# Layer norm ahead of the feed-forward moved into the cross-attention stage of a decoder layer

## The edit

The layer norm is done in cross-attention on `xout` while that is in SBUF: statistics in unit 3 of the next batch, root in unit 4, normalising in unit 5, the largest absolute value in unit 7 (for the last batch all at the end). The stage `normalise_and_first_weights` is gone. The gate stage prepares all twelve gate weights itself, and its loops start five steps earlier, at n = -5. A mask tile is replaced by a broadcast of the identity.

```diff
-        PIECES = [... [("km", 2), ("kv", 3), ("qt", 0), ("kv", 4), ("km", 3), None],
-                  [("kv", 5), ("km", 4), ("km", 5), ("kr", 0), ("qt", 1), ("kr", 1)],
-                  [("ks", 0), ("ks", 1), ("wo", 2), ("ks", 2), ("qt", 2), None],
-                  ...
-                  [("qt", 4), ("wo", 3), None, ("qt", 5), None, None]]
+        PIECES = [... [("km", 2), ("kv", 3), ("qt", 0), ("kv", 4), ("km", 3), None, ("ns", 0), None],
+                  [("kv", 5), ("km", 4), ("km", 5), ("kr", 0), ("qt", 1), ("kr", 1), ("nr", 0), None],
+                  [("ks", 0), ("ks", 1), ("wo", 2), ("ks", 2), ("qt", 2), None, ("nn", 0), None],
+                  ...
+                  [("qt", 4), ("wo", 3), ("np", 0), ("qt", 5), None, None, None, None]]
-        ORDER = ("m0 a5 s0 l0 p0 s1 m1 w3 w4 w5 a1 p1 m2 s2 p2 s3 a2 z0 m3 n0 s4 a3 p3 s5 a4 x "
-                 "p4 w0 w1 w2 p5").split()
-        DVE_ORDER = "m0 l0 m1 p0 m2 p1 m3 p2 x n0 p3 p4 p5".split()
+        ORDER = ("m0 a5 s0 l0 p0 p6 s1 m1 w3 w4 w5 a1 p1 m2 s2 p2 s3 a2 z0 m3 n0 s4 a3 p3 s5 a4 x "
+                 "p4 w0 w1 w2 p5 p7").split()
+        DVE_ORDER = "m0 l0 m1 p0 m2 p1 m3 p2 x n0 p6 p3 p4 p5".split()
...
+            def store_normal(b):                       # SyncE, unit 5
+                sp.wait_ge(n_done, at(b, 1, 1))
+                sp.dma_start(xn_v[b], normal[:, :, :]).then_inc(n_out, 16)
...
+            def normal_root(b, _):                     # ScalarE, "nr"
+                act.wait_ge(n_var_done, at(b, 1, 1))
+                own.done(act.activation(n_root[:, :], n_var[:, :], ACT.Ln))
+                act.activation(n_root[:, :], n_root[:, :], ACT.Exp, scale=-0.5).then_inc(n_root_done, 1)
+
+            def normalise(b, _):                       # ScalarE, "nn"
+                act.wait_ge(n_refined, at(b, 1, 1))
+                wait(act, n_peaked, at(b, 1, 0))
+                wait(act, n_out, at(b, 16, 0))
+                for q in range(NQ):
+                    m = act.activation(normal[:, q, :], xout[:, q, :], ACT.Identity, bias=n_offset[:, q:q + 1],
+                                       scale=n_root[:, q:q + 1])
+                m.then_inc(n_done, 1)
...
-                                  piece_bank[...][0:4, 0:2 * SEQ], own_tile[:, :, :].rearrange("p s t -> p (s t)"),
+                                  ident[0:4, 0:4, None].broadcast_to([4, 4, TQ]), ALU.mult).then_inc(shift_done, 1)
...
+            def statistics(b, _):                      # VectorE, "ns"
+                dve.wait_ge(wo_read, at(b, 4, 4))
+                wait(dve, n_refined, at(b, 1, 0))
+                for q in range(NQ):
+                    m = dve.bn_stats(n_stats[:, q, :], xout[:, q, :])
+                own.done(m)
+                for q in range(NQ):
+                    m = dve.bn_aggr(n_moments[:, q, :], n_stats[:, q, :])
+                own.done(m)
+                dve.tensor_scalar(n_var[:, :], n_moments[:, :, 1], LN_EPS, None, ALU.add).then_inc(n_var_done, 1)
+
+            def refine_normal(b, _):                   # VectorE, "nr"
+                dve.wait_ge(n_root_done, at(b, 1, 1))
+                refine_root(dve, own, n_root[:, :], n_var[:, :], n_newton[:, :])
+                dve.scalar_tensor_tensor(n_offset[:, :], n_moments[:, :, 0], -1.0, n_root[:, :], ALU.mult, ALU.mult).then_inc(n_refined, 1)
+
+            def normal_peak(b, _):                     # VectorE, "np"
+                dve.wait_ge(n_done, at(b, 1, 1))
+                own.done(dve.tensor_reduce(n_peak[:, :], normal[:, :, :], AX.X, ALU.max, apply_absolute_value=True))
+                dve.tensor_tensor(peak_x[0:TQ, :], peak_x[0:TQ, :], n_peak[:, :], ALU.max).then_inc(n_peaked, 1)
...
-    NW = 3 * FT - FIRST
+    NW = 3 * FT
+    AHEAD = 5
...
     def tile_at(n, phase):
+        if n < 0:
+            t = n + AHEAD + 1 - phase
+            return t if 0 <= t < CTILES else None
...
-    WSTART = [w - 1 if w < UP else 9 + 3 * (w - UP) for w in range(NW)]
+    WSTART = [w - AHEAD if w < UP else 9 + 3 * (w - UP) for w in range(NW)]
...
-            for t in range(CTILES):
+            for t in range(2):                         # TensorE
                 turn_x(t)
-            for n in range(NS):
-                product(n)
+            for n in range(-AHEAD, NS):
+                if n >= 0:
+                    product(n)
...
-            unit_scale(own, dve, s, 0, (None, 1.0), s.s_x, s.r_x)
-            for t in range(CTILES):                    # VectorE
-                quantise_x(t)
-                low(t)
-            for w in weights_at(-1, 0):
-                scales(w)
-            for n in range(LAST):
+            for n in range(-AHEAD, LAST):
...
+                    if n == -AHEAD:
+                        dve.wait_ge(x_whole, 1)
+                        unit_scale(own, dve, s, 0, (None, 1.0), s.s_x, s.r_x)
...
         with semaphores(nc) as sem:
-            normalise_and_first_weights(nc, arena, ident, sem, x2, xn_dram, w_gate, wg, s)
-        with semaphores(nc) as sem:
-            gate_then_up(nc, arena, ident, sem, xn_dram, ...)
+            gate_then_up(nc, arena, ident, sem, xn, peak_x, ...)
```

More of the change, by code:

```diff
@@ L969, with cross_attention @@
 KVW = KVH * XD
[L972 removed]
+def cross_attention(nc, ident, ctx_t, qn, x1, wkv_t, wo_t, norm_w, x2, xn, peak_x, NB=BATCH):
     q_v = qn.rearrange("b (q p) (h d) -> b p q h d", p=TQ, d=XD)
@@ L986, in cross_attention @@
     x2_v = x2.rearrange("b (q p) d -> b p q d", p=TQ)
+    xn_v = xn.rearrange("b (q p) d -> b p q d", p=TQ)
     with semaphores(nc) as new_semaphore, ExitStack() as ctx:
@@ L1030, in cross_attention @@
         xout = sb("xout", [TQ, NQ, D])
+        normal = sb("normal", [TQ, NQ, D])
+        n_stats = sb("n_stats", [TQ, NQ, 6])
+        n_moments = sb("n_moments", [TQ, NQ, 2])
+        n_var, n_root, n_newton, n_offset, n_peak = [sb(f"n_{name}", [TQ, NQ]) for name in ("var", "root", "newton", "offset", "peak")]
         max_bank = ctx.enter_context(nc.psum_tensor("b_max", [P, 1024], F32))
@@ L1055, in cross_attention @@
         wo_done, wo_read = sem("wo_done"), sem("wo_read")
+        n_var_done, n_root_done, n_refined = sem("n_var_done"), sem("n_root_done"), sem("n_refined")
+        n_done, n_peaked, n_out = sem("n_done"), sem("n_peaked"), sem("n_out")
         own_dve, own_act = sem("own_dve"), sem("own_act")
         U = 8
-        PIECES = [[("kt", 3), ("kt", 4), ("kt", 5), ("sv", 1), ("kv", 0), None],
[7 rows of a table removed]
+        PIECES = [[("kt", 3), ("kt", 4), ("kt", 5), ("sv", 1), ("kv", 0), None, None, None],
[7 rows of a table added]
         def next_batch(kind, n):
@@ L1108, in walk @@
                         continue
-                    if kind == "wo" and n < 2:
+                    if kind in ("ns", "nr", "nn", "np") or (kind == "wo" and n < 2):
                         if back:
-                            do["wo"](b - 1, n)
+                            do[kind](b - 1, n)
                     elif not next_batch(kind, n):
@@ L1191, in slot @@
                     store(b - 1)
+                if u == 5 and back:
+                    store_normal(b - 1)
                 if u == 3:
@@ L1214, in front0, with last @@
                     load_q(0, n)
-            steps(sp, front0, slot, lambda: store(NB - 1))
+            def last():
+                store(NB - 1)
+                store_normal(NB - 1)
+            steps(sp, front0, slot, last)
             sp.wait_ge(x2_out, 16 * NB)
+            sp.wait_ge(n_out, 16 * NB)
         @block.tensor
@@ L1405, in split_values @@
                 act.activation(v[:, :, 2 * half:2 * half + 2, :], kv[:, :, 1, 2 * half:2 * half + 2, :], ACT.Copy).then_inc(v_done, 1)
-            do = {"s": exponent, "n": reciprocals, "l": high_attn, "kv": keys_values, "kr": key_root,
+            def normal_root(b, _):
[10 more added lines that the diff above has]
+                m.then_inc(n_done, 1)
+            do = {"nr": normal_root, "nn": normalise, "s": exponent, "n": reciprocals, "l": high_attn, "kv": keys_values, "kr": key_root,
                   "kt": high_k, "qt": high_q, "sv": split_values}
@@ L1424, in last @@
                 high_attn(NB - 1, U - 1, 0)
+                normal_root(NB - 1, 0)
+                normalise(NB - 1, 0)
             act.preload_act_table_set("natural_log_exp_and_others")
@@ L1503, in residual @@
                     wait(dve, x2_out, at(b, 16, 0))
+                    wait(dve, n_done, at(b, 1, 0))
                 if half == 1:
@@ L1507, in residual @@
                 dve.tensor_tensor(xout[:, q, :], bank[0:TQ, 0:D], before[:, q, :], ALU.add).then_inc(wo_read, 1)
-            do = {"m": maximum, "x": shift, "n": quotients, "l": low_attn, "wo": residual, "km": mean_squares,
+            def statistics(b, _):
[10 more added lines that the diff above has]
+                dve.wait_ge(n_root_done, at(b, 1, 1))
+                dve.wait_ge(n_var_done, at(b, 1, 1))
```

(141 more changed lines are left out.)

21 lines of the change are left out of this document (8 added, 13 removed), and 8 rows, old and new, of the table PIECES.

## The program it belongs to

```python
def _layernorm(x, axis=-1, eps=1e-05):
    m = jnp.mean(x, axis=axis, keepdims=True)
    v = jnp.var(x, axis=axis, keepdims=True)
    return (x - m) / jnp.sqrt(v + eps)

def act_qdq(x):                        # one scale for the whole tensor
    qmax = 2.0 ** (ACT_BITS - 1) - 1.0
    scale = jnp.maximum(jnp.max(jnp.abs(x)) / qmax, 1e-12)
    return jnp.clip(jnp.round(x / scale), -qmax - 1.0, qmax) * scale

def _L0_ffn_ref(x, w_gate, w_up, w_down):
    x = act_qdq(x)
    up = act_qdq(x @ lpbq_dequant(w_up).T)      # 4-bit weights in blocks of 32
    gate = act_qdq(x @ lpbq_dequant(w_gate).T)
    sig = fixed_qdq_u16(jax.nn.sigmoid(gate))
    gate = act_qdq(gate * sig)
    o = act_qdq(gate * up)
    return o @ lpbq_dequant(w_down).T

x = x + self_attention(_layernorm(x), ...)
x = x + cross_attention(ctx_1024, _layernorm(x), ...)
x = x + _L0_ffn_ref(_layernorm(x), w_gate, w_up, w_down)
```

## Where the time went without the edit

| | |
|---|---|
| profiled execution, its own time | 3659.77 us |
| its span in the profile | 3658.1 us |
| PE busy | 3158.5 us (86%) |
| DVE busy | 2487.0 us (68%) |
| ACT busy | 1947.7 us (53%) |
| POOL busy | 1300.9 us (36%) |
| last cross-attention residual begins | 2689.41 us |

### Profiler output for the unedited kernel

The page is one execution under the profiler, slowest core; times in us unless marked ns, Lnnn a source line. Parts: engine busy times, 40 slices in busy tenths (PEclk is TensorE's granted clock), DMA queues, the critical chain, the costliest instruction groups (busy, mean ns, idle before and its releaser), DMA issues. The chain is left out here.

```text
span 3658.1 us, 58020 instructions
## 1 busy us (share of the span) xinstructions
PE 3158.5 (86%) x17440; PEld 2310.9 (63%) x17440; DVE 2487.0 (68%) x4317; ACT 1947.7 (53%) x4469; POOL 1300.9 (36%) x1166
## 2 busy tenths in 40 slices
PE   6999999789489999999999999999936999980699
PEld 4777777567356666666666666666525887760487
DVE  7888888467466666666666666666766666778753
ACT  4677777545344545544455454444433335767763
POOL 3333333224255555555555555555521110000000
PEclk9999999889799999999999999999967999995899
DMA  1111111033311111111111111111034455879774
GB/s 62 42 31 31 31 40 32 26 115 126 98 43 40 45 44 32 47 31 44 39 44 46 32 45 41 35 47 39 16 144 160 141 176 195 282 256 388 259 258 149
DMA packets 289061, 342.91 MB, mean 94 GB/s; under 512 B 137760, under 2 KB 162336, under 8 KB 287776
## 3 DMA queue, kind: packets, MB, share of 16 engines
q1 hardware_dynamic: 284608, 320.40, 27.6%
q0 software_dynamic: 4320, 20.97, 1.5%
HBM read 228.04 MB, written 113.25 MB: 93 GB/s over the span
## 5 line engine op out<-in xcount | busy, mean ns | idle before, releaser
L1562 POOL TENSOR_TENSOR b_summed<-b_summed,b_expo 125x448 f32<-125x448 f32 x512 | 605.7, 1183 | 389.8 <-ACT b_expo L1388 366.8
L1476 DVE TENSOR_REDUCE b_neg_max<-b_max 112x1 fp32r<-112x750 f32 x512 | 480.1, 938 | 385.0 <-PE b_max L1279 383.0
L1388 ACT ACTIVATE b_expo<-b_score 125x448 f32<-125x448 f32 x768 | 404.8, 541 | 524.0 <-PE b_score L1299 514.4
L1279 PE MATMUL b_max<-b_k_split,b_q_twice 128*112 128x512 f32 (+1 forms) x1024 | 299.8, 374 | 78.4 <-DVE b_neg_max L1476 78.1
L1313 PE MATMUL b_pv<-b_expo,b_v 125*64 125x224 f32 x3072 | 348.0, 362 | 0.0
L1299 PE MATMUL b_score<-b_q_twice,b_k_split 128*125 128x448 f32 x768 | 296.6, 386 | 28.4 <-ACT b_expo L1388 28.3
L703 POOL TENSOR_TENSOR a_prob<-a_prob,a_inv_total 112x448 f32<-112x448 f32 (+1 forms) x128 | 164.6, 1307 | 348.9 <-DVE a_inv_total L629 348.9
L1279 PEld LDWEIGHTS b_max<-b_k_split,b_q_twice 128*112 128x112 f32 x1024 | 146.6, 176 | 222.4 <-DVE b_neg_max L1476 152.7
L1299 PE MATMUL b_score<-b_q_max,b_k_max 128*125 128x448 f32 x768 | 281.5, 367 | 0.0
L1313 PEld LDWEIGHTS b_pv<-b_expo,b_v 125*64 125x64 f32 x3072 | 198.4, 136 | 114.7 <-issue 49.4
L67 PE MATMUL d_prod<-f_wd_high,f_d_ot_high 128*128 128x512 f32 x336 | 132.8, 395 | 139.2 <-DVE f_d_ot_low L2387 139.2
(11 more groups left out here) (304 smaller groups left out, 8649.2 us busy)
## 6 DMA issues: line engine op xcount, KB each, us to landing
b_q<-qn SPq DMA_DIRECT2D x512, 56.0 KB, 2.0
b_craw<-in_ctx_t_dram SPq DMA_DIRECT2D x96, 250.0 KB, 2.7
gate<-f_g_out SPq DMA_DIRECT2D x84, 256.0 KB, 2.0
f_g_in<-gate SPq DMA_DIRECT2D x42, 512.0 KB, 4.0
up<-f_g_out SPq DMA_DIRECT2D x84, 256.0 KB, 2.2
f_o_u<-up SPq DMA_DIRECT2D x42, 512.0 KB, 9.1
f_d_p<-gated SPq DMA_DIRECT2D x72, 256.0 KB, 4.4
f_d_u<-up SPq DMA_DIRECT2D x72, 256.0 KB, 4.7
```

Of the source, the lines that this page charges most:

```text
L1279: m = pe.matmul(max_bank[0:TQ, c0:c1], q_twice[:, h, q * TQ:(q + 1) * TQ], k_split[:, j, c0:c1], start=True, stop=True)
L1388: act.activation(expo[place(u, t)][:, :], score_bank[t % 2][0:CW, 0:2 * SEQ], ACT.Exp).then_inc(exp_done, 1)
L1476: dve.tensor_reduce(neg_max[:, s:s + 1], max_bank[0:TQ, 0:CTX], AX.X, ALU.max, negate=True).then_inc(max_done, 1)
L1562: pool.tensor_tensor(summed[u % 2][:, :], first_[:, :], second[:, :], ALU.add).then_inc(summed_done, 1)
```

## Forecast, written ahead of the run

It took TensorE to bound cross-attention, and everything between the last residual and first gate product to lie on the path that sets the end. 3659.4 - 50 (tail) + 10 (cross-attention) = 3619 us, range 3606 to 3635 us.

## On the chip

Change in run time: +1.5%.

| | before | after |
|---|---|---|
| time, median | 3659.36 us (3657.23 to 3662.52, 4 runs) | 3715.2 us (3712.55 to 3718.42, 4 runs) |
| profiled execution, its own time | 3659.77 us | 3714.11 us |
| its span in the profile | 3658.1 us | 3712.4 us |
| PE / DVE / ACT / POOL busy | 3158.5 / 2487.0 / 1947.7 / 1300.9 us | 3207.3 / 2518.4 / 1955.2 / 1324.6 us |

The changed kernel is slower: the ratio is 1.015, with a 95% interval of 1.0138 to 1.0163.

The account below looks back on a forecast made before the run.

Parts of the forecast that it names:

- 50 us less at the end of cross-attention and behind it: Last x2 store to first gate product: 86.1 us becomes about 34, a gain of 52, less 2 us of TensorE.
- 10 us more inside it: Cross-attention: the inserted layer norm work costs an estimated 0.6 us a batch over 16 batches, 10 us in all.
- TensorE bounds the stage and most of the insertion falls into idle time: Cross-attention: TensorE busy 277.1 of 300 us, VectorE 203.9, so inserted work costs only 0.6 us a batch.
- The peak ahead of the shift: Unit 7 of cross-attention: the peak precedes the shift the next scores wait for; counted within 0.6 us a batch.
- The strongest way to the other side: Cross-attention: VectorE-TensorE maximum chain passes on all 4 us a batch, 64 us lost, kernel at 3673 us; slower had chance 0.02.
- About 5 us before the store of xn; then the close of 6.2 us.: After the last x2 store: the last batch's statistics, normalising, roots and hand-offs take about 5 us, then the close 6.2 us.
- I estimate 17.6 becomes 22.5 us: Gate prologue: four more gate weights add some eight VectorE passes, partly hidden in its waits, lengthening it to 22.5 us.
- 2 us of TensorE: Gate and up products: ten instead of eight weight tiles turned between the products, allowed 2 us.

## Review

### Why the prediction was wrong

The forecast was 3619 us, by 50 us less at the end of cross-attention and behind it and 10 us more inside it. The kernel takes 3715.2 us, against 3659.36 before.

**Main cause.** Two of the layer norm's small pieces, the refinement of the root and the peak, stand in VectorE's written order right ahead of work for which TensorE waits. Each batch became 6.5 us longer and cross-attention as a whole 95.4 us, against 46.3 us gained between its last store and the first gate product. With the same pieces moved to places where VectorE sat idle (both ahead of a third maximum of a unit), the kernel took 3636.2 us: 79.0 us less, 75.9 of them in cross-attention, and the change gained 23.6 us over the kernel before (3659.81 us beside it). Of the two, moving the refinement alone gave 47.2 us back, moving the peak alone 33.9 us.

**"TensorE bounds the stage and most of the insertion falls into idle time", 0.6 us a batch.** This is the step that failed. It was worked out from averages over 300 us, 204 us of VectorE beside 277 us of TensorE. The idle time of VectorE lay in other places than the insertions. To tell where a batch lost time, take the steps between the starts of VectorE's shift, the operation that makes, of a unit's four maxima, the input of the next scores. The statistics in unit 3 cost nothing, as forecast: there the next rough scores, the products of which VectorE takes a maximum, come behind a projection of twelve matmuls. The refinement in unit 4 cost 4.3 us a batch: in unit 5 only two pairs of scores stand ahead of the rough scores that need the maximum. When VectorE did it (and, in unit 3, the statistics) behind its work for the keys' root instead of ahead of it, but still ahead of that maximum, the step from the shift of unit 4 to that of unit 5 stayed at 16.76 us (17.02 in the changed kernel, 12.69 before), so the late maximum carries it.

**The peak ahead of the shift.** The prediction named this place and this mechanism; the size was off. It allowed 0.6 us a batch for all that is inserted, the peak included, and moving the peak alone gave back 33.9 us over 15 batches, 2.3 us each. The trace has 1.21 us of reduction and 0.75 us for the update behind it, between the maximum and the shift.

**The strongest way to the other side.** It was the right chain, the maxima that VectorE and TensorE hand back and forth, but with chances of 0.02 for slower and 0.03 for the same it counted for far too little. Its rule, every inserted microsecond passed on at full length, 4 us a batch, is not what the traces show: 1.7 us of statistics cost nothing, and a refinement of 0.75 us, as it takes when GpSimd is idle, cost 4.3. Two things made it so dear. The small operations were longer beside a busy GpSimd: two of the refinement's operations of 0.16 us lasted 0.68 and 0.99 us. And TensorE, after its wait of 3.5 us, ran on at a lower granted clock: 0.66 over the window 1185 to 1190 us, in which twelve products took 2.13 instead of 1.36 us. In the same step of one batch, 4.0 us were lost: 2.4 us are the longer wait (3.51 against 1.10), and the rest, 1.6 us, goes with the slower matmuls. The Trainium skill, in "TensorE: Matmul & The Clock Gate", section "HAM oscillation — how this bites in real kernels", describes this pattern: TensorE pauses, comes back at its lower level, and does so again in every round of a loop. This trace agrees, with 0.96 to 0.97 of the full clock over 1400 to 2600 us where it was 1.00 before.

**ScalarE was not it.** The two normalising passes, 1.5 us among the exponentials of unit 5, were the rival. With them cut to 8 of 512 columns the kernel took 3714.65 us, no change.

**"About 5 us before the store of xn; then the close of 6.2 us."** Right: 11.1 us from the store of x2 to the first load of the gate stage, 11.2 forecast.

**"I estimate 17.6 becomes 22.5 us" for the gate prologue.** It became 28.6 us. The prediction counted VectorE's passes and left GpSimd out, which stood idle for 7.15 us between its reduction over the partitions and its first division, although the divisor was ready at 2800.67 us, before the reduction began. ScalarE's rounding waited for that division, and the first x tile stood behind the rounding. With the first two divisions given to VectorE the prologue took 22.2 us.

**"2 us of TensorE" for two more turned weights.** The gate and up products took 0.7 us more in the trace of the changed kernel, and between 0.3 less and 1.2 more in the seven traces with the change.

**Left open.** 5.0 us more lie between the last up product and the first down product, in code that the change does not touch: the loads of `up` there land after 9.6 us in the median instead of 9.1, in all seven traces with the change. No run shows why. Of the 95.4 us, 19.5 us remain after both moves, of which 0.45 us a batch in each of the steps between the shifts of units 3, 4 and 5 came with the refinement's new place; a better place was not tried.

### What to carry to other kernels

A share of idle time doesn't tell what an insertion costs: look for what the other engine waits for next behind the place where it goes, and put it ahead of a wait that is there already. A TensorE stall that comes once in every round of a loop can cost more than its length: here the matmuls behind it ran at the lower clock. When work moves from an engine that is busy to a prologue, list every engine of the prologue, also the one that does only a single reduction.

### What the runs showed of the hardware

**Small VectorE operations beside a busy GpSimd.** The refinement's first operation, 112x2 elements, took 0.16 us when GpSimd was idle (last batch) and 0.51 to 1.13 us in the 14 or 15 batches of each of the seven traces in which it started while a GpSimd addition of exponentials (125x448) was running. It then ended 0.01 to 0.02 us behind that addition, wherever in the addition it had begun; in one batch, for example, it ran from 1180.35 to 1181.03 us and the addition from 1179.83 to 1181.02. The third operation did the same (0.97 to 0.99 us), and the update of the peak too (0.33 to 0.77 us). The second and fourth, which never started inside such an addition, kept 0.16 us in every batch. And where a move put the third operation, or the update of the peak, outside GpSimd's work, it took 0.16 us. So what a small operation costs there is what is left of the GpSimd instruction in which it falls. The Trainium skill states in "GPSIMD Engine Reference", section "Key points", that GpSimd shares its SBUF interfaces with VectorE and that they contend in VectorE instructions in a 2-port perf mode or with two SBUF inputs. These operations have two such inputs, and the trace agrees for them. The variance of the keys' root, 125x24, has one such input and behaved the same: 1.12 us behind the refinement and 0.70 us before the change, each time up to 0.03 to 0.04 us behind the end of a GpSimd addition, and 0.18 us where GpSimd was idle; no run shows in which mode it ran.

**GpSimd after a reduction over the partitions.** Its first plain operation began 7.15 us after the reduction in the changed kernel, with nothing in the profile that it waited for. The reduction itself, the first work of GpSimd in its stage, began 8.4 us after its input was ready (2796.76 to 2805.15 us), and in the kernel before 7.6 us after it. With its first two divisions taken away its next plain operation began 6.85 us after the end of the reduction, but there it waited for VectorE until 0.3 us before its start. The Trainium skill, in "GPSIMD Engine Reference", section "Instruction dispatch", says that the first call of a freshly loaded kernel pays about 6 us for loading code, with no instruction in the profile; 7.15 us is near that, and no run here separates the load from the rest.

**The clock.** A TensorE pause of 3.0 to 3.5 us once per batch of 109 to 112 us came with a fall of its granted clock to the lower level, 1.2 GHz, during the pause or within 1.2 us behind it, in all 14 batches of each of the five traces that have it. With both moves that pause was 1.3 us, the clock never fell at it, and the mean over 1400 to 2600 us was 0.99. It still fell in five batches between the shifts of units 5 and 6, where TensorE had paused for 1.8 us. Over these 14 batches the lower level was granted for 109 us in all in the changed kernel, 17 us with both moves and 3 us in the kernel before.
